# Gathering the first 16 tiles of the first edge pass during the setup, and splitting the first pass's clears between two engines

**Profiler page.** The page is one execution under the profiler, slowest core; times in us unless marked ns, Lnnn a source line. Parts: engine busy times, 40 slices in busy tenths (PEclk is TensorE's granted clock), DMA queues, the critical chain, the costliest instruction groups (busy, mean ns, idle before and its releaser), DMA issues. The chain is left out here.

```text
span 11291.9 us, 135050 instructions
## 1 busy us (share of the span) xinstructions
PE 5780.6 (51%) x30105; PEld 4841.3 (43%) x30105; DVE 4723.1 (42%) x16306; ACT 1133.8 (10%) x2570; POOL 6814.7 (60%) x7484
## 2 busy tenths in 40 slices
PE   5555333334555544291777764344355556963333
PEld 4555323334554422161777733333244445833332
DVE  6666333333444401185666623333311213833334
ACT  0000000000000001180000000000122223820000
POOL 5666666665666654507666646666566665836665
PEclk6666555556666666555999975555666667975555
DMA  2111121112333311001666621111356655531111
GB/s 77 45 45 45 24 58 46 46 46 76 90 90 90 88 36 48 1 7 49 186 186 186 185 90 46 46 45 46 70 154 158 159 153 143 159 112 46 46 46 47
DMA packets 666146, 935.82 MB, mean 83 GB/s; under 512 B 276164, under 2 KB 445164, under 8 KB 665500
## 3 DMA queue, kind: packets, MB, share of 16 engines
q0 software_dynamic: 271328, 605.65, 20.2%
q1 hardware_dynamic: 295136, 324.43, 9.4%
q10 hardware_dynamic: 99548, 4.42, 0.7%
HBM read 790.93 MB, written 143.03 MB: 83 GB/s over the span
## 5 line engine op out<-in xcount | busy, mean ns | idle before, releaser
L556 PE MATMUL sage_windows<-sage_hot,sage_message 128*128 128x128 f32 x4992 | 1082.9, 394 | 1345.2 <-DVE sage_hot L388 595.5
L556 PE MATMUL block_windows<-block_hot,block_message 128*128 128x128 f32 x3328 | 943.1, 417 | 1292.2 <-DVE third_acc L476 429.6
L556 PEld LDWEIGHTS sage_windows<-sage_hot,sage_message 128*128 128x128 f32 x4992 | 972.9, 293 | 1455.5 <-issue 805.3
L556 PEld LDWEIGHTS block_windows<-block_hot,block_message 128*128 128x128 f32 x3328 | 762.0, 300 | 1419.7 <-issue 805.4
L1988 POOL DMA_INDIRECT eh_message<-t_q,all_position x880 | 833.2, 947 | 521.4 <-issue 243.4
L374 POOL DMA_INDIRECT block_message<-t_rel,all_src x832 | 790.2, 950 | 573.5 <-issue 210.4
L476 DVE TENSOR_TENSOR first_acc<-first_acc,sage_windows 128x128 f32 (+1 forms) x1664 | 590.9, 355 | 1179.0 <-remote 634.5
L374 POOL DMA_INDIRECT rgcn_message<-t_rel,all_src x832 | 789.6, 949 | 475.8 <-issue 204.0
L374 POOL DMA_INDIRECT gat_message<-t_h,all_src x832 | 790.3, 950 | 461.4 <-remote 202.8
L556 PE MATMUL gat_windows<-gat_hot,gat_message 128*128 128x128 f32 x6656 | 900.8, 292 | 327.9 <-issue 216.5
L374 POOL DMA_INDIRECT sage_message<-t_s,all_src x832 | 789.8, 949 | 460.4 <-issue 196.0
(11 more groups left out here) (429 smaller groups left out, 10362.0 us busy)
## 6 DMA issues: line engine op xcount, KB each, us to landing
eh_window<-t_p SPq DMA_DIRECT2D x880, 64.0 KB
t_hidden<-eh_hidden SPq DMA_DIRECT2D x110, 512.0 KB
sc_rows<-t_hidden SPq DMA_DIRECT2D x110, 512.0 KB, 3.5
eh_low_rows<-t_low SPq DMA_DIRECT2D x110, 256.0 KB
t_rel<-n_h SPq DMA_DIRECT2D x49, 512.0 KB, 2.6
eh_message<-t_q,all_position POOLq DMA_INDIRECT x880
block_message<-in_x,all_src POOLq DMA_INDIRECT x832
sage_message<-t_x,all_src POOLq DMA_INDIRECT x832
```

The lines of the kernel that those rows point to most:

```text
L556: last = nc.tensor.matmul(ps[k][:, b, :], message[u][:, f:f + P], hot[:, u, j * P:(j + 1) * P], start=(j == 0), stop=(j == heads - 1))
```

**Old kernel.**

| what | before |
|---|---|
| timed runs, median of 3 | 9339.45 us |
| the profiled execution, its own time (span) | 11291.9 us |
| PE / DVE / ACT / POOL busy in that span | 51% / 42% / 10% / 60% |
| setup, until the first instruction of the first pass | 0 to 32 us |
| first pass, from its first gather to VectorE's last cast | 32.8 to 1251.2 us |

**Reference program.**

```python
def _L0_gnn_ref(feat, src, dst, W_neigh, b_neigh):
    n = feat.shape[0]
    msg = feat[src]
    h_sum = jax.ops.segment_sum(msg, dst, num_segments=n)
    deg = jax.ops.segment_sum(jnp.ones((src.shape[0],), dtype=feat.dtype), dst, num_segments=n)
    h_neigh = jnp.where(deg[:, None] > 0, h_sum / jnp.maximum(deg, 1.0)[:, None], 0.0)
    return h_neigh @ W_neigh.T + b_neigh

x = _layernorm(x + _L0_gnn_ref(x, src, dst, L0_gnn_W_neigh, L0_gnn_b_neigh), axis=-1)
x = _layernorm(x + _L1_gnn_ref(...), axis=-1)   # two SAGE passes, attention, relations
x = _layernorm(x + _L2_gnn_ref(...), axis=-1)   # edge network with batch norm
x = _layernorm(x + _L3_gnn_ref(...), axis=-1)   # relations
```

**Patch.** Setup has a small index array loaded from `src` on the SP queue ahead of the loads of `dst` and `src`, and GpSimd issues the first 16 gathers of the first pass there, after its memsets, into message buffers that lie in the memory of `inv_degree`. The first pass's GpSimd loop begins at its second turn. ScalarE clears the second half of `m.acc` (the degrees) and `blank`; VectorE builds its eight one-hots first, clears the first half of `m.acc`, then sets `position`, waits for ScalarE and writes the two columns of `blank` that aren't zero.

```diff
@@ edge_setup
+        first_index = sb("first_index", [P, U], I32)
         @block.gpsimd
             nc.gpsimd.memset(ea[:], 0.0).then_inc(padded, 1)
+            pool.wait_ge(first_in, 16)
+            for u in range(U):
+                pool.indirect_dma_start(m.first_messages[u], None, a["x"],
+                                        bass.IndirectOffsetOnAxis(ap=first_index[:, u:u + 1], axis=0)).then_inc(m.edge.gathered[u], 16)
         @block.sync
+            with nc.allow_non_contiguous_dma("one index for each edge of the first tiles"):
+                sp.dma_start(first_index[:], a["src"][0:U * P].rearrange("(t p) -> p t", p=P)).then_inc(first_in, 16)
             sp.wait_ge(dst_padded, 1)
             load_edges(sp, raw[:, 0], a["dst"], 1, dst_in)
@@ aggregate
-        message = [sb(f"message{u}", [P, row]) for u in range(U)]
+        message = m.first_messages if n == 0 else [sb(f"message{u}", [P, row])[:] for u in range(U)]
+            @block.scalar
+            def _(act):
+                records_of = blank[:].rearrange("p n k -> p (n k)")
+                nc.scalar.activation(m.acc[:, 1, :], m.column[:].to_broadcast([P, ACCW]), ACT.Copy, scale=0.0).then_inc(acc_cleared, 1)
+                nc.scalar.activation(records_of, m.column[:].to_broadcast([P, (DUMP + 2 * P) // P * REC]), ACT.Copy, scale=0.0).then_inc(blank_cleared, 1)
         @block.gpsimd
-            for it in range(ITERS):
+            for it in range(1 if n == 0 else 0, ITERS):
         @block.vector
-            if places_edges:
-                link = chain(dve, m)
-                link(nc.vector.memset(blank[:], 0.0))
-                nc.vector.memset(blank[:, :, 0:1], -1.0).then_inc(zeros_ready, 1)
-                nc.vector.memset(blank[:, :, 1:2], float(ROWS)).then_inc(zeros_ready, 1)
+            if turns0 == 0:
+                nc.vector.memset(m.norm[:], 0.0).then_inc(e.window_used, HU)
+            for u in range(HU):
+                one_hot(slice(u, u + 1), u)
+            if clear:
+                nc.vector.memset(m.acc[:, 0:1 if places_edges else outs, :], 0.0).then_inc(cleared, 1)
+                dve.wait_ge(cleared, 1)
             if places_edges:
                 ...
                 nc.vector.tensor_copy(position[:, T - 1:T], dump[:, 1:2]).then_inc(placed, 1)
-            if turns0 == 0:
-                nc.vector.memset(m.norm[:], 0.0).then_inc(e.window_used, HU)
-            if clear:
-                nc.vector.memset(m.acc[:, 0:outs, :], 0.0).then_inc(cleared, 1)
-                dve.wait_ge(cleared, 1)
-            for u in range(HU):
-                one_hot(slice(u, u + 1), u)
+                dve.wait_ge(acc_cleared, 1)
+                dve.wait_ge(blank_cleared, 1)
+                nc.vector.memset(blank[:, :, 0:1], -1.0).then_inc(zeros_ready, 1)
+                nc.vector.memset(blank[:, :, 1:2], float(ROWS)).then_inc(zeros_ready, 1)
@@ gnn_blocks
+        m.inv_degree = sb("inv_degree", [P, ROWS])
+        m.first_messages = [m.inv_degree[:, u * P:(u + 1) * P] for u in range(U)]
         with nc.cleanup_on_exit():
             edge_setup(nc, m, a)
-        m.inv_degree = sb("inv_degree", [P, ROWS])
```

More of the change, by code:

```diff
@@ L182, in edge_setup @@
             "ident_ready", "dst_ready", "src_ready", "high_ready", "low_ready", "rel_ready", "kinds_ready", "keyed", "key_kept", "rec_kept")
+        first_in = sem("first_in")
         base_turned, turned, kept_act, kept_dve = sem("base_turned", "turned", "kept_act", "kept_dve")
@@ L337, in aggregate @@
         starts_made, starts_used = sem("starts_made", "starts_used")
+        acc_cleared, blank_cleared = sem("acc_cleared", "blank_cleared")
         rank, position = (sb("rank", [P, T]), sb("position", [P, T])) if places_edges else (None, None)
@@ L373, in _ @@
                         pool.wait_ge(e.tile_done, done0 + (it - 1) * U + u + 1)
-                    pool.indirect_dma_start(message[u][:], None, table,
+                    pool.indirect_dma_start(message[u], None, table,
                                             bass.IndirectOffsetOnAxis(ap=index[:, it * U + u:it * U + u + 1], axis=0)).then_inc(e.gathered[u], 16)
```

**Effect.** The kernel needs nearly the same time, 0.13% less.

| | before | after |
|---|---|---|
| median, timed side by side (21 runs each) | 9338.15 us | 9326.2 us |
| lowest to highest | 9333.71 to 9344.0 | 9319.47 to 9331.19 |
| ratio after / before, 95% interval | | 0.9987 [0.9981, 0.9993] |
| span of the profiled execution | 11291.9 us, and 9338.6 us in a second profile | 9326.1 us |

The kernel takes 12 us less (9338.15 - 9326.2 = 11.95). It is 0.13%: faster by the interval, and less than the 0.2% from which the prediction counts a change as faster.

What follows compares the result with a forecast made beforehand. The prediction took GpSimd's gathers to bound the first pass's start, and a ring of gather, product and add the rest. 16 us gained less 3 us of setup made 13 us, so 9326 us, range 9314 to 9341.

Steps and rivals of the forecast that it cites:

- the 0.2%: Whole kernel: chance 0.27 of faster by over 0.2%, 0.66 of within 0.2%, 0.07 of slower by over 0.2%.
- the first product behind all eight one-hots: Start of first pass, before the change: first product stood behind the 10.72 us clear and the one-hots ending at 55.2 us.
- The pass's gain: First pass: 10 us kept if VectorE's start decides, 19 us if GpSimd's does; 16 us taken.
- A ring of gather, product and add: First pass after its opening gathers: claimed to bound the kernel there; no size given.
- The setup's loss: Setup: 2048 4-byte index elements ahead of the destinations, and 16 gathers sharing DMA engines with edge loads, cost 3 us.
- The sum of 16 - 3 = 13 us: Whole kernel: the pass's 16 us gain against the setup's 3 us gives 13 us, 0.14%.
- The sizes of the clears: ScalarE's clears in the first pass: 5.1 us for 6400 elements, 3.0 us for 3592, done near 42 us.
- VectorE's first turn: First pass: starts near 45 us rather than 55.2 us, 10 us gained.
- The way to the other side: Setup: the 4-byte index load delays the destinations and all setup by over 20 us; kernel about 9347 us.

**Why the prediction was right, and where steps of it missed.**

**The main cause.** In the first pass GpSimd issues its gathers one after the other, one every 1.25 us, with no room between them. In seven profiles it was idle for no longer than 0.31 us before any gather behind the 25th of the kernel (the ninth of the second turn of 16). So the pass ends about 1014 us after that one: the last gather started 1012.3 to 1016.6 us after it, while its own start lay anywhere from 50.8 to 75.6 us. The change takes both the first sixteen gathers and a good part of VectorE's clears out of the way, and the 25th gather starts 14.76 us earlier (65.74 us before, 50.98 after), the last one 13.74 us earlier, and the kernel takes 11.95 us less (9338.15 to 9326.2 us). On another chip it took 12.47 us less (9337.27 to 9324.8 us).

**Neither half of the change does it alone.** With only the gathers moved into the setup the kernel took 9345.99 us beside 9344.52 for the kernel before: GpSimd then waited 29.96 us for the first product, which stood behind VectorE's clears. With only the clears split and VectorE reordered it took 9343.71 us beside the same 9344.52: VectorE's first add came 11.6 us earlier, but GpSimd still had its sixteen gathers of 1.25 us to issue first. GpSimd's first turn (33.1 to 52.9 us) and VectorE's clears with the one-hots behind them (33.1 to 55.5 us) stood side by side; only when both shrink does the 25th gather start much earlier. The prediction put the first product behind all eight one-hots. TensorE began it at 54.27 us, 0.43 us after the first of them began.

**The pass's gain, put at 16 us between 10 (if VectorE's start decides) and 19 (if GpSimd's does): right in size, in part by luck.** VectorE's first add came 9.67 us earlier (57.03 to 47.36), the seventeenth gather 19.3 us earlier (55.76 to 36.46), both near the bounds. Which of the two decides had been left open and bridged by a number between them. The traces have the answer. The first eight gathers of the second turn need only the products that the eight windows allow; the ninth needs VectorE's first two adds, and in the four profiles in which it waited for them it started 3.62 or 3.63 us after the first. Before the change GpSimd's own chain set the ninth gather's start: 65.74 us, where the adds would have allowed 57.03 + 3.62 = 60.65, an estimate. After it the adds set it: 50.98 us, where GpSimd's chain alone would have come 4.56 us earlier (a gap of 4.86 us where 0.30 is usual). So the gain of 14.76 us belongs to neither chain, and nothing in the prediction singled out 16. From there the late start of VectorE costs GpSimd one to one: with ScalarE clearing four times over, VectorE's first add and the 25th gather both came 24.7 us later than with the change as it is, and the kernel took 26.2 us more (9350.98 beside 9324.8 us).

**A ring of gather, product and add bounds the pass after its start: this step fell.** It was read from a profiled execution of 11291.9 us, 21% longer than the timed runs. In that one GpSimd waited for longer than its usual 0.3 us before some 120 of the gathers behind the 25th, up to 3.1 us, and was idle for 402 us among them. In a profile of the same kernel with a span of 9338.6 us it was idle there for 243 us, and waited for a product longer than 0.3 us only once in the pass, for 2.8 us at the seventeenth gather. The pass is bound by the issue of gathers alone, which is why all but 1 us of the 25th gather's gain reached the pass's end. The Trainium skill, in GPSIMD Engine Reference, section 4, "When to use GPSIMD", says that a DMA issued through GpSimd has its descriptors made by GpSimd's own cores. The trace fits it: GpSimd is busy for 0.95 us with every gather, 776.0 us for 816 of them. What it does in that time no run here shows. The missed step changed no term of the forecast's sum, as the 16 us were taken from the start of the pass alone.

**The setup's loss, put at 3 us: too much.** The first pass's first instructions on VectorE start at 33.11 us before and 34.53 after, so 1.4 us later. In seven profiles they start at 33.77 to 35.11 us with the gathers in the setup (five) and at 32.73 and 33.11 us without (two), 1.4 us apart on average. The load of the edge attributes, which held TensorE, accounts for little of that: its wait ended at 15.89 to 17.08 us with the gathers in the setup and at 15.89 and 16.34 us without. The rest is open. The gathers themselves ran slower there, 1.13 us each on average and up to 1.83 us, but GpSimd then stood idle for 7.97 us, so this cost nothing.

**The sum of 16 - 3 = 13 us came out because both terms were too large.** The last gather of the pass is 13.74 us earlier, in which the setup's 1.4 us are contained: about 15.2 us gained in the pass where 16 had been put, and 1.4 lost where 3 had been put. Of the 13.74 us, 11.95 show in the kernel's time; two profiles of the kernel after have their last gathers 1.0 us apart.

**The sizes of the clears were close.** ScalarE's clears were put at 5.1 and 3.0 us, from 0.74 ns an element, and took 5.54 and 3.18. They ended at 43.1 us, where 42 had been said, and VectorE didn't wait for them: its last copy to the positions ended at 44.2 us. VectorE's first turn was said to start near 45 us and did at 47.25. The Trainium skill, in ScalarE: Activation LUTs, section "Rules for kernel authors", gives about 0.83 ns for each element; the trace agrees, with (5.54 - 3.18) us for 6400 - 3592 elements, 0.84 ns.

**The way to the other side, that the load of the indices delays the setup by over 20 us: it didn't.** The load of 2048 separate indices, issued at 0.71 us, was there before GpSimd's memsets ended: the first gather started at 5.92 us, 0.17 us after them. The cast of the destinations, whose load stood behind it on the queue, began at 6.81 us before and after.

**What to carry to other kernels.**

Where one engine issues without a gap for a whole stage, find the first instruction from which its chain never waits again, and ask what holds that one up; time won ahead of it on one chain is worth nothing while another still holds it. Two chains of like length that run beside each other must both be shortened; here each alone measured as no change (1.5 us more and 0.8 us less, within the noise). Compare the span of a profiled execution with the timed runs before reading its waits: an engine that seems to wait in turns may have no slack at all.

**What the runs showed that was not expected.**

- The same kernel, unchanged, was profiled at 11291.9 us with a mean granted TensorE clock of 0.662 and at 9338.6 us with 0.651, so it wasn't that clock that made the first one long. Why it was long stays open.
- A load of 2048 elements of 4 bytes each took 0.45 us to issue and was done within 5.2 us (0.71 us to the first gather's start at 5.92). The loads behind it were not seen to wait for it: the cast of the sources began at 8.17 to 9.01 us in five profiles with it and at 8.48 and 8.72 us in two without.
- Clears cost nearly the same on both engines: 5.39 us on VectorE and 5.54 us on ScalarE for 6400 elements in each partition, 3.05 and 3.18 us for 3592.
- Between the two adds that the 25th gather waits for after the change, VectorE counts a block of edges by source for 1.08 us. The two adds start 1.51 us apart (47.36 and 48.87), where the next two start 0.62 us apart (48.87 and 49.49). With the count behind the second add the gather could start about 0.9 us earlier, an estimate from these rows that no run tried.
